# First quad of a block scaled into PSUM by ScalarE, and squared from its raw rows

**Trace summary.** The page is one execution under the profiler, slowest core; times in us unless marked ns, Lnnn a source line. Parts: engine busy times, 40 slices in busy tenths (PEclk is TensorE's granted clock), DMA queues, the critical chain, the costliest instruction groups (busy, mean ns, idle before and its releaser), DMA issues.

```text
span 755.2 us, 2910 instructions
## 1 busy us (share of the span) xinstructions
PE 152.8 (20%) x502; PEld 33.9 (4%) x502; DVE 476.8 (63%) x431; ACT 478.3 (63%) x591; POOL 505.5 (67%) x524
## 2 busy tenths in 40 slices
PE   0212010231120121212004141020123112012135
PEld 0000000000000000000000000000000000000001
DVE  5284453789632769881546989250988954195967
ACT  2676840988559069872933988178098856906983
POOL 6777774577777537777764677767457777753770
PEclk9995555555555555555555555555555555555556
DMA  7677774467777537676764667667556777752760
GB/s 223 180 204 195 205 203 119 125 185 203 192 207 202 156 88 200 183 199 186 204 169 122 168 183 204 181 179 203 141 138 184 204 194 203 203 168 79 202 181 25
DMA packets 33685, 131.95 MB, mean 175 GB/s; under 512 B 8641, under 2 KB 8769, under 8 KB 33634
## 3 DMA queue, kind: packets, MB, share of 16 engines
q0 software_dynamic: 32768, 130.06, 62.8%
q1 hardware_dynamic: 800, 1.31, 0.6%
q10 hardware_dynamic: 98, 0.40, 0.2%
HBM read 131.72 MB, written 0.01 MB: 174 GB/s over the span
## 4 chain that ended last, share of the span: by engine, by line
POOL 37%; ACT 20%; issue 19%; another core or an unknown queue 17%; DVE 4%; DMA 2%; POOLq 0%; PE 0%; ACTq 0%; DVEq 0%
POOL gathered L214 37%; ACT gathered L230 9%; ACT squares L236 7%; ACT squares L242 3%; DVE squares L405 3%; DMA gathered<-emb,index_rows 2%; DMA index_raw<-index 0%; DVE running_ps L421 0%; DVE added_up L421 0%; DVE weighted_hidden L481 0%; DVE weighted L391 0%; DVE weighted_late L501 0%; POOLq L210 0%; PE hidden_ps L355 0%
## 5 line engine op out<-in xcount | busy, mean ns | idle before, releaser
L214 POOL DMA_INDIRECT gathered<-emb,index_rows x512 | 504.0, 984 | 229.8 <-issue 167.8
L405 DVE SCALAR_TENSOR_TENSOR squares<-squares,w_ps 128x1984 f32<-128x1984 f32 (+1 forms) x128 | 273.5, 2166 | 0.0
L230 ACT ACTIVATE gathered<-gathered,values 128x496 f32<-128x496 f32 x372 | 230.6, 695 | 6.9 <-DMA gathered<-emb,index_rows 6.9
L421 DVE SCALAR_TENSOR_TENSOR running_ps<-gathered,running_ps 128x1984 f32<-128x1984 f32 x45 | 100.2, 2228 | 144.4 <-issue 74.0
L236 ACT ACTIVATE squares<-gathered 128x3968 f32<-128x3968 f32 (+1 forms) x62 | 165.4, 2669 | 0.0
L249 ACT ACTIVATE sum_squared<-sum_ps 128x496 f32<-128x496 f32 x16 | 9.3, 583 | 230.1 <-remote 223.7
L297 PE MATMUL sum_ps<-gathered,weights 128*32 128x496 f32 x248 | 57.0, 1013 | 241.8 <-ACT sum_squared L249 99.2
L242 ACT ACTIVATE squares<-gathered,values 128x496 f32<-128x496 f32 x140 | 87.0, 695 | 21.0 <-DMA gathered<-emb,index_rows 19.2
L310 PE MATMUL sum_ps<-added_up,own_sample 128*32 128x496 f32 x128 | 30.1, 1034 | 342.8 <-issue 224.4
L481 DVE SCALAR_TENSOR_TENSOR weighted_hidden<-hidden_ps,w_all 128x1024 f32<-128x1024 f32 x16 | 19.5, 1222 | 98.0 <-remote 79.2
L335 PE MATMUL hidden_ps<-w_b,value_rows 33*128 33x512 f32 x64 | 60.4, 1097 | 0.0
(11 more groups left out here) (37 smaller groups left out, 17.2 us busy)
## 6 DMA issues: line engine op xcount, KB each, us to landing
gathered<-emb,index_rows POOLq DMA_INDIRECT x512
w_all<-w SPq DMA_DIRECT2D x1, 760.0 KB
values<-value SPq DMA_DIRECT2D x1, 256.0 KB, 3.0
value_rows<-value_t ACTq DMA_DIRECT2D x1, 256.0 KB
index_raw<-index SPq DMA_DIRECT2D x1, 240.0 KB, 4.5
w_b<-w ACTq DMA_DIRECT2D x1, 128.0 KB
index_raw<-index SPq DMA_DIRECT2D x1, 16.0 KB, 2.9
w_b<-b ACTq DMA_DIRECT2D x1, 4.0 KB
```

Source lines behind the costliest of these rows:

```text
L214: nc.gpsimd.indirect_dma_start(out=gathered[:, n % slots, j, :], out_offset=None, in_=emb, in_offset=bass.IndirectOffsetOnAxis(ap=index_ro ...
L230: return nc.scalar.mul(rows_of_one, rows_of_one, values[:, g:g + 1])
L405: return nc.vector.scalar_tensor_tensor(of, of, -0.5, w2_ps[:, 0:dim].unsqueeze(1).to_broadcast([P, quads_of.stop - quads_of.start, dim]), ...
L421: nc.vector.scalar_tensor_tensor(added_up[:, i % 2] if last_add(n) else sums, gathered[:, n % slots], 1.0, gathered[:, n % slots - 1] if s ...
```

**Starting point.**

| | before |
|---|---|
| measured, median of 3 | 752.07 us |
| profiled execution, its own time | 757.04 us |
| its span | 755.2 us |
| GpSimd busy | 505.5 us (67%), 524 instructions |
| ScalarE busy | 478.3 us (63%), 591 instructions |
| VectorE busy | 476.8 us (63%), 431 instructions |
| TensorE busy | 152.8 us (20%), 502 instructions |
| mean granted TensorE clock | 0.559 |

**Reference program.**

```python
gathered = table[f, xi[:, f]]            # for each of 32 fields: [B, 32, 496]
e = gathered * xv[:, :, None]
s = jnp.sum(e, axis=1)
qi = 0.5 * (s * s - jnp.sum(e * e, axis=1))
h = jax.nn.relu(xv @ W1 + b1)
x = jnp.concatenate([qi, h], axis=1)
return x @ W2 + b2                       # [B, 1]
```

**Patch.** Quad 0 of each block is still scaled by ScalarE, but the product goes into `running_ps` (PSUM), and its slot keeps the raw rows. VectorE then adds every further quad to `running_ps`; its first add no longer reads two slots. Quad 0 is squared from raw rows, four activations with the values as scale, behind quad 2. Quads 1 and 2 are now squared as the pair, behind quad 3, and quads 4 and 5 as before, behind quad 7. Before it writes into PSUM, ScalarE waits for all adds of the block before.

```diff
-    square_of = {3: 1, 0: 2, 1: 2, 2: 3, 7: 4, 4: 5, 5: 5, 6: 6}
+    square_of = {0: 1, 3: 2, 1: 3, 2: 3, 7: 4, 4: 5, 5: 5, 6: 6}
...
-                return nc.scalar.mul(rows_of_one, rows_of_one, values[:, g:g + 1])
+                return nc.scalar.mul(running_ps[:, j, 0:dim] if s == 0 else rows_of_one, rows_of_one,
+                                     values[:, g:g + 1])
...
+            def begin_sums(n):
+                if n > 0:
+                    act.wait_ge(added, n // quads * adds)
+                for j in range(GROUPS):
+                    scale(n, j)
...
             for n in range(all_quads - 1):
                 i, s = n // quads, n % quads
-                if s == 4 and i == end:
-                    square_scaled(n - 2, 1)
                 act.wait_ge(fetched[n % slots], (n // slots + 1) * 16 * GROUPS)
-                if by_tensor(n):
-                    place_free(n)
-                    for j in range(GROUPS):
-                        last = square_rows(n, j)
-                    last.then_inc(squared, 1)
+                if s == 0:
+                    begin_sums(n)
+                    if i > 0:
+                        square_scaled(n - 2, 1)
+                elif by_tensor(n):
+                    square_quad(n)
                 else:
-                    for j in range(GROUPS):
-                        last = scale(n, j)
-                    last.then_inc(scaled, 1)
-                if s == 3 or s == 7:
-                    square_scaled(n - 3, 2)
-                elif (s == 4 and i < end) or (s == 0 and i > 0):
-                    square_scaled(n - 2, 1)
+                    scale_quad(n)
                 if s == 1 and i > 0:
                     square_sums(i - 1)
+                elif s == 2:
+                    square_quad(n - 2)
+                elif s == 3:
+                    square_scaled(n - 2, 2)
+                elif s == 7:
+                    square_scaled(n - 3, 2)
...
             def add_quad(n):
                 i, s = n // quads, n % quads
-                dve.wait_ge(scaled, wide_with(n))
-                if n > 1:
+                dve.wait_ge(scaled, adds_with(n))
+                if s > 1:
                     dve.wait_ge(added, adds_with(n) - 1)
...
                 nc.vector.scalar_tensor_tensor(added_up[:, i % 2] if last_add(n) else sums,
-                                               gathered[:, n % slots], 1.0,
-                                               gathered[:, n % slots - 1] if s == 1 else sums,
-                                               ALU.mult, ALU.add).then_inc(added, 1)
+                                               gathered[:, n % slots], 1.0, sums, ALU.mult, ALU.add
+                                               ).then_inc(added, 1)
```

More of the change, by code:

```diff
@@ L44, in by_tensor @@
         return n % quads in (end_quads if n // quads == end else block_quads)
-    def wide_with(n):
-        return n // quads * len(wide) + wide.index(n % quads) + 1
     def adds_with(n):
@@ L57, in last_add @@
         return n % quads == (2 if n // quads == end else quads - 2)
-    square_of = {3: 1, 0: 2, 1: 2, 2: 3, 7: 4, 4: 5, 5: 5, 6: 6}
-    end_square_of = {3: 1, 0: 2, 1: 2, 2: 3, 4: 4, 5: 5, 6: 6}
+    square_of = {0: 1, 3: 2, 1: 3, 2: 3, 7: 4, 4: 5, 5: 5, 6: 6}
+    end_square_of = {0: 1, 3: 2, 1: 3, 2: 3, 4: 4, 5: 5, 6: 6}
     def squared_with(n):
@@ L258, in square_scaled, with scale_quad, square_quad @@
                 place_free(n)
-                act.wait_ge(scaled, wide_with(n + count - 1))
+                act.wait_ge(scaled, adds_with(n + count - 1))
                 square(n, count, slice(0, GROUPS)).then_inc(squared, 1)
+            def begin_sums(n):
[3 more added lines that the diff above has]
+                    scale(n, j)
+            def scale_quad(n):
+                for j in range(GROUPS):
+                    last = scale(n, j)
+                last.then_inc(scaled, 1)
+            def square_quad(n):
+                place_free(n)
+                for j in range(GROUPS):
+                    last = square_rows(n, j)
+                last.then_inc(squared, 1)
             act.wait_ge(values_loaded, 16)
```

**Predicted.** GpSimd's gathers were taken to set the pace, 640 us of the 755.2 us span. From 752 us, 17 us of shorter halts came off, 5 us for the second buffer and 2 us of ScalarE work went on: 742 us, between 729 and 762.

**Outcome.** The edit cost 1.1% of the run time.

The changed kernel took 760.15 us (median of 8 runs, 757.77 to 763.46) against 751.72 us before; the ratio is 1.0108, with a 95% interval of 1.008 to 1.0136. Timed once more, beside the last of the experiments, it took 757.85 us against 748.07 us, ratio 1.0136 (1.0117 to 1.0154). So it is slower, by 8 to 10 us. The profiled execution of the kernel before (757.04 us) was some 5 us longer than that kernel's median, that of the changed kernel (760.6 us) was an ordinary one; the two spans, 755.2 and 758.8 us, therefore show less than the measured difference.

The account below looks back on a forecast made before the run.

Parts of the forecast that it names:

- The shorter release: Squaring quad 0 alone after quad 2 frees the first buffer 2.5 us after quad 2 instead of 6.0 us: 3.5 us earlier.
- the second slot would cost 1 us: The second buffer, freed by the later pair, is needed four gathers (5 us) later; about 1 us an event comes back.
- five such events are worth 17 us at the end: Five GpSimd halts at full buffers, each waiting for the pair's square, shorten by 3.5 us: 17 us off the kernel.
- all their other parts: A GpSimd halt's first two parts: 3.4 us, then 7.98 us until a signal; the third is 3.59 us for ScalarE's squares.
- the 0.95 us for all of them: GpSimd spends 0.95 us on a gather and 0.30 us before the next, so 512 need 640 us.
- their number and their size of 2.23 us: VectorE's adds stay as many and as long as before, 2.23 us each.
- The way to the other side: ScalarE's new wait for VectorE's last add puts held-back work behind five releases: 34 us lost, about 770 us; slower: chance 0.12.
- ScalarE's work: ScalarE pays 0.74 us more a block, 12 us in all, mostly hidden in its idle time; 2 us taken as visible.

**Why the prediction was wrong.**

**The measured cause.** The change took away something that had been useful by accident. Before, VectorE's first add of a block read two SBUF operands, and in most blocks that held a gather of GpSimd up by 0.9 to 2.0 us; the change took some 20 us of such hold-ups away (the gathers went from 504.0 to 484.3 us). GpSimd, freed, gained almost nothing: its idle time grew by 18 us in the profiles, its last gather ended 1.8 us sooner, the end behind it took 5.4 us longer, and by the medians the kernel was 8 to 10 us slower than before. When one VectorE instruction a block was made to read two SBUF operands again, with all the rest of the change in place, the kernel went from 757.85 to 751.31 us: 6.5 us of a loss of 9.8 us (757.85 - 748.07). A pause of 1.4 us a block on GpSimd, with no such operand, did the same (750.69 us), so it is the delay that helps and not what the operand does elsewhere. So the main part of the loss is the missing lull in the gathers.

The loss needs a second thing, a late signal in front of the adds. TensorE's signal for the hidden layer comes 28 us after its matmuls' rows end (364.6 to 392.6 us), VectorE stands in front of it with two adds undone, ScalarE stands in its new wait for the last of them (17.9 us), and GpSimd halts 4.9 and 3.4 us. With the hidden layer taken behind the last add this path is cut: ScalarE's waits for the last add fell from 107.4 to 1.2 us, and the kernel took 749.92 us, 0.9985 of the kernel before, with no gather held up at all.

**The shorter release.** The prediction held that squaring quad 0 alone frees the first slot 3.5 us sooner and that the second slot would cost 1 us. That is what the trace shows: the wait of 3.6 us for the pair's square is gone, and one of 1.0 us for the next slot stands in its place. This part of the mechanism was right.

**The step that failed: five such events are worth 17 us at the end.** The forecast was 742 us, 10 us faster, and the kernel became 8 to 10 us slower; that 760.15 us still lies within the stated 729 to 762 us is owed to the width of the range. The sum took the number of halts and all their other parts as given, and subtracted one part from the end. The halts are not a list of costs but what is left when the rest of the loop is slower than GpSimd. They came back for other slots, 4.9 us for VectorE's add of quad 5, 3.4 us for ScalarE's square of quad 6, 2.7 and 2.3 us for signals of TensorE, and they came every second block (92.8 us apart) in place of every third (138 us), so that a block takes 46.4 us where it took 46.0 us in the profile before. GpSimd's idle time before gathers went from 229.8 to 247.7 us where the prediction had it fall by 12 to 17.

**What was left out of the sum.** The page before gives the gathers a mean of 984 ns, and a single one takes 0.95 us: that is 20 us in twelve long gathers under VectorE's first add. The prediction took the 0.95 us for all of them, and of the adds it said only that they keep their number and their size of 2.23 us. Had it been counted, as a gain, the forecast would have been worse: the 20 us were gained on GpSimd and lost again.

**The way to the other side.** The prediction named the new wait, with 770 us if ScalarE's held-back work came behind every release. The wait did show (17.9 us, and the halt of 3.4 us behind it), but it is no cause alone: added to the kernel before it made no difference that could be measured (ratio 0.9988, 0.9895 to 1.008), and with the products in SBUF and the wait kept the kernel took 747.44 us, less than without the wait (751.38 us). So the runs show a cost of the wait only where VectorE's last add is late. (The 747.44 and 751.38 us were timed beside a kernel before of 750.02 us.)

**ScalarE's work.** The prediction put 12 us of added work in and 2 us of it on the end; 10.6 us were added. The changed kernel with its products in SBUF and the wait kept has all of that work (489.7 us busy) and was at 0.995 of the kernel before (0.989 to 1.001), so no cost of it shows.

**What stays open.** Why TensorE's signals are late while the gathers run is not shown. It is not the length of the matmuls (32 columns in place of 512: the same 32 us from their start to VectorE's use of them) nor the granted clock (757.27 to 758.37 us at either level).

How a lull helps is seen only in part. The trace's own record of signals has the hidden layer's 28.0 to 28.1 us late in every second block of the changed kernel from the sixth block on, and 0.01 us behind the matmuls' end in those between that it holds, which follow the halts of 4.9 and 3.4 us. The signal of the finished sum came 14.8 to 15.7 us late in those blocks between, in the changed kernel timed for the second time, and 13.0 to 13.8 us with the pause; but the hidden layer's signal stayed 27 to 28 us late with the pause too, so the step from these 2 us to the 7 us of the whole is argued.

Of the 9.8 us, about 3 us did not come back with either lull. The kernel with its products in SBUF and the wait kept, at 0.995 of the kernel before, lies 1% below the 1.0053 of the one with the hold-up; whether that is the PSUM writes or the place and number of the hold-ups (16 gathers over 1.5 us against 12) was not separated. The kernel with the hidden layer taken later writes into PSUM and was at 0.9985, which speaks against a large cost of these writes.

**What to carry to other kernels.**

A halt of a producer at full buffers is not a price that can be struck off; ask which signal the loop waits for, and what comes of it when the producer arrives there sooner. A kernel need not gain when an engine that is first in the busy table, but also idle at full buffers, is made faster, and this one lost; a deliberate delay, here of 1.4 us a block, is a cheap test of that. And an in-order engine should take a step that waits for a late signal behind the steps that others wait for: moving one such step gave back about 8 us here (757.85 to 749.92 us).

**What the runs showed of the hardware.**

- A VectorE instruction with two SBUF operands held the gather that GpSimd began under it: 2.83 us in place of 0.95 us under the add, 2.33 us under the weighing that reads w2 from SBUF. Every gather over 1.5 us in these two kernels and in the one with the products in SBUF and the wait kept (12, 12 and 16 gathers, 1.8 to 3.0 us) ended 0.8 us behind such an instruction. There was none over 1.5 us in the changed kernel, where every VectorE instruction in the blocks has an operand in PSUM. The section "Who interferes with whom" of the Trainium skill's page "SBUF — State Buffer" names this pair of instructions. The same section infers that a VectorE instruction with two inputs leaves descriptor generation on GpSimd alone; for these indirect gathers the rows show the opposite, and the measurement decides.
- TensorE's completion signals can lag far behind the ends that a trace shows. Those ends are modelled; the true arrival is read from whoever waits. Here it was 28 us after the modelled end with 512 columns and 30.9 us (392.68 - 361.74) with 32, and 0.01 us in the next block, behind GpSimd's halts of 4.9 and 3.4 us.
- Added work made a kernel faster: 20.9 us more on GpSimd took 7 us off the whole (757.85 to 750.69 us).
